# Moving the first two chunks of the last expert layer out of the attention loop

## What was changed

`turn_x` of chunks 0 and 1 and the first two products of chunk 0 move behind `turn_scores(15)` and the projection of chunk 2. Behind `values(15)` four products of constants are added, and then one wait for both turned chunks. The turns go to banks 2 and 3 in place of bank 1. The order of products and router, and of ACT's work behind the loop, is altered accordingly, and DVE's `e_apply(1)` moves from behind `normalise(15)` to ahead of it. `constants(out, n)` is n products of the identity with a 256-column tile.

```diff
         def turn_bank(k, c):
-            return bank[6 if k == 0 else 0 if c == 2 else 1]
+            return bank[6 if k == 0 else 2 + c if c < 2 else c % 2]
...
 # ScalarE, in the loop over t
                 if t and t % 2 == 0:
                     save_values_T(t // 2 - 1)
-                if t == T - 2:
-                    experts(1, 0)
...
 # ScalarE, behind the loop
             take_turned(T - 1)
+            experts(1, 0)
+            save_values_T(T // 2 - 1)
             experts(1, 1)
-            save_values_T(T // 2 - 1)
-            expert_gelus(1, 0, 0, 4)
+            expert_gelus(1, 0, 0, 5)
             take_attended(NC - 1)
-            expert_gelus(1, 0, 4, E)
+            expert_gelus(1, 0, 5, E)
...
 # TensorE, turn_x
-                elif c < 2:
-                    pe.wait_ge(s["e_norm"], c + 1)
-                    pe.wait_ge(s["pos_saved"], NC // 2)
-                    pe.wait_ge(s["d_add"], 2)
-                    pe.wait_ge(s["x_xT"], x)
                 else:
                     pe.wait_ge(s["x_xT"], x - 1)
...
 # TensorE, expert_up
-                    if k == 1 and c == 0 and e == 0:
-                        pe.wait_ge(s["s_sub"], 2 * T)
-                    if k == 1 and c == 0 and e == 2:
-                        pe.wait_ge(s["p_ready"], 2 * T)
                     if k == 1 and c == 1 and e == 2:
-                        pe.wait_ge(s["x_xT"], NC + 2)
                         pe.wait_ge(s["pos_saved"], NC // 2)
                         pe.wait_ge(s["comb_done"], NC)
...
 # TensorE, in the loop over t
-                if t == T - 2:
-                    turn_x(1, 0)
-                if t == T - 1:
-                    expert_up(1, 0, 0, 2)
-                    turn_x(1, 1)
                 turn_scores(t)
...
 # TensorE, behind the loop
+            for c in range(2):
+                pe.wait_ge(s["e_norm"], c + 1)
+                turn_x(1, c)
             values(T - 1)
-            expert_up(1, 0, 2, 4)
+            constants(bank[5][:, 0:HB], 4)
+            pe.wait_ge(s["x_xT"], NC + 2)
+            expert_up(1, 0, 0, 2)
             values_back(T // 2 - 1)
             router(0)
+            expert_up(1, 0, 2, 4)
             router(1)
             expert_up(1, 0, 4, 6)
             turn_attended(NC - 1)
...
 # VectorE, in the loop over t
-                if t in (11, 15):
+                if t in (11, 14):
                     e_apply(c - 2)
```

## The computation

```python
h = h + _L1_attn_ref(_layernorm(h, axis=-1), ...)   # softmax(q k) mixed with positions, times v, projected
h = h + _L1_ffn_ref(_layernorm(h, axis=-1), ...)

# _L1_ffn_ref, 8 experts, top 2, D = 64, hidden 128
xn = (x - mu) * rsqrt(var + EPS) * gamma + beta
logits = xn @ Wr + br
w = softmax(top_vals)                # of the two largest logits
for e in range(E):
    h = gelu(xn @ W1[e] + b1[e])
    y = y + (h @ W2[e] + b2[e]) * w_full[..., e, None]
```

## Where the time went without the edit

| what | value |
|---|---|
| median of 3 runs | 613.21 us |
| lowest, highest | 612.34, 616.77 us |
| the profiled execution's own time | 613.21 us |
| its span | 611.2 us |
| PE busy | 543.3 us, 89% |
| DVE busy | 426.9 us, 70% |
| ACT busy | 356.4 us, 58% |
| POOL busy | 352.9 us, 58% |
| share of the chain that ended last | PE 52%, DVE 21%, POOL 9%, ACT 7% |

### Its profile

One profiled execution on the slowest core, in us unless ns is written; L12 is line 12 of the kernel. 1 busy time (PEld: TensorE's weight loads), 2 busy tenths in 40 slices (PEclk: granted clock), 3 DMA queues, 4 the chain that ended last, 5 costly groups with the idle time before them and its releaser, 6 DMA issues.

```text
span 611.2 us, 12433 instructions
## 1 busy us (share of the span) xinstructions
PE 543.3 (89%) x4486; PEld 413.0 (68%) x4486; DVE 426.9 (70%) x1088; ACT 356.4 (58%) x947; POOL 352.9 (58%) x478
## 2 busy tenths in 40 slices
PE   7989999999988776887788887998999889999995
PEld 3556777778534655666677777886667777776785
DVE  4954664433787877799989988899625887867444
ACT  1264444445676765223768887876497577758430
POOL 2597662320270677588999899998457332201445
PEclk9999999999999999988999999999999899999998
DMA  8000000000000333300000000000000000000000
GB/s 278 22 1 1 2 0 1 1 1 1 1 2 1 59 78 81 87 3 2 2 0 2 1 2 2 0 2 1 1 2 1 1 3 1 2 2 1 10 9 18
DMA packets 10860, 10.43 MB, mean 17 GB/s; under 512 B 6000, under 2 KB 9840, under 8 KB 10544
## 3 DMA queue, kind: packets, MB, share of 16 engines
q1 hardware_dynamic: 8080, 7.54, 4.4%
q0 software_dynamic: 2144, 1.75, 1.6%
q10 hardware_dynamic: 576, 0.35, 0.3%
HBM read 5.77 MB, written 0.52 MB: 10 GB/s over the span
## 4 chain that ended last, share of the span: by engine, by line
PE 52%; DVE 21%; POOL 9%; ACT 7%; issue 5%; DMA 4%; SPq 2%; DVEq 0%; POOLq 0%; ACTq 0%
PE bank L1379 8%; PE bank L1367 7%; PE bank L1466 7%; PE bank L1692 5%; PE bank L1758 5%; DMA coefs<-G 3%; DVE bank L2220 3%; PE bank L1640 3%; DVE features L2214 2%; PE bank L1755 2%; PE bank L1807 2%; POOL features L605 2%; SPq L465 2%; DVE features L2190 2%; POOL rstd L398 1%
## 5 line engine op out<-in xcount | busy, mean ns | idle before, releaser
L1466 PE MATMUL bank<-ident,features 128*128 128x128 f32 x604 | 78.8, 280 | 10.0 <-DVE features L2190 7.4
L1466 PEld LDWEIGHTS bank<-ident,features 128*128 128x128 f32 x604 | 69.2, 146 | 18.0 <-DVE features L2190 13.4
L923 ACT ACTIVATE G<-bank,cols 128x512 f32<-128x512 f32 x64 | 43.9, 686 | 53.0 <-PE bank L1367 53.0
L605 POOL TENSOR_TENSOR features<-UV,coefs 128x1024 f32<-128x1024 f32 (+3 forms) x36 | 59.7, 1678 | 2.6 <-DVE UV L2177 2.6
L1379 PE MATMUL bank<-weights,G 128*128 128x128 f32 x512 | 59.9, 275 | 0.0
L1367 PE MATMUL bank<-xs,weights 128*128 128x512 f32 x128 | 57.8, 594 | 0.9 <-ACT xs L914 0.9
L1379 PEld LDWEIGHTS bank<-weights,G 128*128 128x128 f32 x512 | 58.5, 192 | 0.0
L2190 DVE TENSOR_TENSOR features<-UV,bank 128x1024 f32<-128x1024 f32 (+3 forms) x68 | 55.7, 863 | 0.7 <-ACT bank L1006 0.2
L1013 ACT ACTIVATE xs<-UV,coefs 128x32 f32<-128x32 f32 x232 | 50.4, 310 | 0.0
L405 POOL TENSOR_SCALAR rstd<-mv 128x4 f32<-128x4 f32 x8 | 1.6, 194 | 76.4 <-DVE mv L417 76.4
L1013 ACT ACTIVATE sx<-UV,coefs 128x32 f32<-128x32 f32 x200 | 43.4, 309 | 0.0
(11 more groups left out here) (365 smaller groups left out, 1352.6 us busy)
## 6 DMA issues: line engine op xcount, KB each, us to landing
weights<-in_w SPq DMA_DIRECT2D x2, 1024.0 KB, 10.3
features<-in_tok SPq DMA_DIRECT2D x1, 768.0 KB, 5.9
weights<-in_ew SPq DMA_DIRECT2D x4, 128.0 KB, 3.2
weights<-in_ew SPq DMA_DIRECT2D x2, 256.0 KB, 2.9
coefs<-G POOLq DMA_DIRECT2D x16, 25.5 KB, 3.6
rows<-in_rows SPq DMA_DIRECT2D x1, 384.0 KB, 6.4
out_h<-H SPq DMA_DIRECT2D x3, 128.0 KB, 2.0
coefs<-G SPq DMA_DIRECT2D x14, 25.5 KB, 4.5
```

The source lines that it names most:

```text
L605: pool.tensor_tensor(out, u, co, ALU.mult).then_inc(s["held_p"], 1)
L923: act.activation(G[:, 4 * (w % 2) + f, :], up_bank(f)[:], ACT.Gelu, bias=col("b1", 4 * i + f)).then_inc(s["tok_gelu"], 1)
L1466: last = mm(out[:, P * k:P * k + P], x[:, P * k:P * k + P], ident[:], is_transpose=True, start=first and k == 0, stop=last_ and k == n - 1 ...
```

## Expected

PE was taken to set the end, busy for all 38.0 us from 549 to 587. 2.24 + 1.4 - 0.6 = 3.0 us on 613.2 gave 616.2 us, 80% between 613.6 and 618.4.

## Measured

Slower: a run takes 0.8% more time than it did.

| what | before | after |
|---|---|---|
| median of 11 runs each | 614.07 us | 618.02 us |
| lowest to highest of the 11 | 612.34 to 616.77 us | 616.88 to 622.47 us |
| median of all runs on record | | 619.04 us (29 runs, 615.19 to 622.47) |
| profiled execution, its span | 613.21, 611.2 us | 621.83, 619.9 us |
| PE busy in the profiled execution | 543.3 us | 546.6 us |

The ratio on record is 1.008 with a 95% interval of 1.0058 to 1.010. It agrees with the median of the 29 runs, 619.04 us, which is 5.0 us or 1.0081 over 614.07; the 11 runs alone give 4.0 us or 1.0064. In a second comparison on another occasion (10 runs of the same changed kernel, 19 of before) it was 617.72 against 615.70 us, 1.0031 (1.0007 to 1.0055). The changed kernel is slower by 0.3% in one comparison and 0.8% in the other, with intervals from 0.07 to 1.0%.

The account below looks back on a forecast made before the run.

Parts of the forecast that it names:

- the main cause: At t = 15, work filling PE's wait for the exponential leaves; the exponential comes no earlier, and the work returns behind the loop.
- the idle time that the change opens: Ahead of turn_scores(15): PE idles about 1.65 us waiting for the exponential; no further cost was given to it.
- let four products of constants fall inside a wait: Behind values(15): the four products fall inside PE's 1.4 us wait for ACT and cost nothing of their own.
- two products behind the loop: Two expert products leave the wait at t = 15 and lengthen the last stretch by 1.06 us.
- two turns behind the loop: The turns of chunks 0 and 1 return behind the loop at 0.59 us each.
- between values(15) and the first product: PE waits 1.4 us for ACT: chunk 0, then save_values_T(7) (0.60), then chunk 1 (0.78).
- values(14) earlier: At t = 14, without ACT's copy and PE's turn of chunk 0, values(14) and all behind come 0.6 us earlier.
- as foreseen: e_apply(1) ahead of normalise(15) delays DVE by about 1.1 us, covered nearly exactly by ACT's copy of the turned attention.
- The forecast's way to a faster kernel: Less mutual waiting of ACT and PE at t = 14 and 15, hidden waits removed: some 4 us back, 612 us.

## Looking back

### Why the prediction was right in kind and too low in size

**Forecast and outcome.** The prediction forecast 3.0 us more, from 613.2 to 616.2 us. Measured were 5.0 us more in one comparison (619.04 against 614.07 us) and 2.0 in another (617.72 against 615.70). It had the direction and the main cause right. Two of its steps failed. It put nothing on the idle time that the change opens, and in one of two traces of the changed kernel TensorE's clock fell to half behind it, at 1.56 us; and it let four products of constants fall inside a wait, which they outlast (1.92 us in a wait of 1.34).

**The main cause.** The change moves work out of a wait into a stretch where TensorE is never free. In the kernel before, two expert products (1.06 us) and the turn of chunk 1 ran while TensorE waited for the last tile's exponential, and the turn of chunk 0 stood one tile earlier. The change empties that wait without shortening it (from the start of values(14) to the start of turn_scores(15) it is 2.84 us before and 2.82 after), and pays for the work again behind the loop. In a trace of the changed kernel with the clock at 1.00 throughout, the terms are:

| term, us | predicted | measured |
|---|---|---|
| two products behind the loop | +1.06 | +1.06 |
| two turns behind the loop | +1.18 | +0.88 |
| between values(15) and the first product | +1.4 | +1.92 |
| values(14) earlier | -0.6 | -0.67 |
| sum | +3.0 | +3.19 |

The measured stretch is 3.18 us longer (64.92 against 61.74), so the table is closed. The idle time at t = 15 doesn't stand in it, as it was there before, filled.

**The two turns.** They were priced as twice one turn of 0.59 us, read where an expert product stands ahead of the turn. Back to back they take 0.88, 0.44 each. The trace of the kernel before has a row of the same turn with 0.45 us too (at 571.73, behind expert_down), so 0.59 was not the price of a turn wherever it stands.

**The wait and its constants.** The prediction said that TensorE would wait 1.4 us for ScalarE behind values(15), and that the four products of constants would fall inside this wait and cost nothing. The wait is right: with the constants taken out it was 1.34 us bare. The second half failed: the four fp32 products of 128x128 by 128x256 take 1.92 us (0.48 each) at clock 1.00, and set the time themselves. Taking them out shortened the stretch from 64.92 to 64.45 us, both with the gap left empty and with it filled. This error (0.52 us too low) and that of the turns (0.30 too high) partly cancel, which is luck: the sum came out at 3.0 for 3.19.

**The clock.** The prediction treated TensorE's 1.6 us of idleness as free of cost. In one trace of the changed kernel the granted clock went from 1.00 to 0.50 (1.2 GHz) behind this gap, from about 554.1 to 557.5 us; the products there took longer (turns 1.71 for 0.88 us, values(15) 1.01 for 0.57, constants 2.15 for 1.92, the projection 0.90 for 0.84), together 1.56 us. This is the difference of the two traces of this kernel, 66.47 and 64.92 us. In the other trace, and in that of the kernel without the constants, the same gap was followed by 1.00. In the kernel before the clock was 0.50 elsewhere, from about 481.2 to 484.6 us, and each of the eight traces has such stretches in the part ahead of the change. The Trainium skill, page "TensorE: Matmul & The Clock Gate", section "What's actually happening", says that a gate lets pass only part of the clock's pulses, by how busy the engine has been lately, and that the point at which the clock changes state varies from run to run. The traces agree in the levels, 1.00 and 0.50, and in that executions differ: behind the same gap the clock fell in one and stayed in two. So it is not shown that the gap brought the clock down, only that it fell in one of three traces with the gap left empty and in none of five without it, which is too few to tell from chance. That a filled gap keeps the clock is not shown either: with three constants in it the clock stayed 1.00, but so it did twice without them.

**The time.** The sum started from 613.2 us, the median of 3 runs, and the median of 11 was 614.07. 3.2 us on top is 617.3. Measured were 619.04 us over 29 runs, 618.02 over 11 of them (ratio 1.0058 to 1.010), and, in a second comparison, 617.72 against 615.70 (ratio 1.0007 to 1.0055). The second, the runs with the gap filled (1.0051, and 1.0039 without constants) and those with only the constants taken out (1.0063, interval 1.0040 to 1.0086) agree with 3.2 us or 0.5%, or 2.7 us without constants; the first asks for at least 3.6 us, so more than the undisturbed sum. A clock that falls behind the gap in many of the executions would give this, but it is not shown. The record has only the mean clock of each execution. It averages 0.983 over the 29 executions of the changed kernel in the first comparison and 0.985 over the ten in the second; the kernel before has 0.985 over 32 other executions. By estimate one more stretch of 3.4 us at half clock lowers the mean by 0.003 (half of 3.4 over 615). So the first comparison would fit with one such stretch more in most executions. But single executions of the changed kernel range from 0.975 to 0.993, the mean doesn't say where the clock fell, and of the kernel before only one execution of that comparison has a clock on record (0.986). What made the first comparison larger than the second stays open.

**What was feared and did not happen.** The normalisation of chunk 1 now stands ahead of the last tile's, which delays VectorE's last subtraction by 1.0 us (it ends 2.91 us after the start of values(13) before, 3.94 after). In the changed kernel the last subtraction ended at 551.18 and the exponential began at 551.31, right behind ScalarE's copy (551.24), so it fitted with 0.1 us to spare, as foreseen. With only this edit and five gelus in place of four ahead of ScalarE's last copy of the attention, put into the kernel before, the stretch was 61.65 us, for 61.74 without them. The forecast's way to a faster kernel, hidden waits that the new order of router and products would take away, was not there: TensorE had none in the stretch behind the loop before, and adding the new order to the kernel before made one of 0.7 us, as it took away the two products that covered ScalarE's save of the last values.

### What to carry to other kernels

- When work is moved out of a loop, ask what released the instruction behind it. If that was another engine, the work was filler: removing it wins nothing there, and it is paid in full wherever its engine is the bottleneck.
- Products of constants put into a wait are free only up to its length. Take their length from the spacing of the chain's rows, not by eye: here 1.92 us stood in a wait of 1.34.
- For a change of half a per cent, measure the touched stretch from a common instruction to a common end. The unchanged part ahead of it moved by up to 5 us from trace to trace here; the stretch repeated to 0.1 us between traces with the same clock (61.74 and 61.65; 64.92 twice), and was 66.47 us where the clock fell.

### What the runs showed of the hardware

- The same idle gap of TensorE, 1.6 us, was followed, 1.7 us after its end, by half clock for about 3.4 us in one execution of a kernel and by full clock in another. One trace of a gap is not enough to price it.
- At half clock the work took nearly twice the time: what filled 3.4 us there took 1.56 us less at full clock.
- Two groups of four 128x128 fp32 transposes took 0.88 us back to back; one such group took 0.59 us behind an expert_up product and 0.45 us behind expert_down.
